# One more TensorE product after each token of the first two stages of a graph network kernel

## The edit

Behind each token of the first two stages for which TensorE has work it issues one more product, of 128 columns of ones (48 rows, bf16) with 512 columns of `sel` (48 rows, bf16), into all of bank 7. Nothing waits for it, it signals nothing, and its result isn't read. `WARM` names 7 tokens of a pass of the first stage and 17 of a pass of the second: 25 x 7 + 25 x 17 = 600 products.

```diff
         BARE = 6
+        WARM = steps_in("X4 X6 Y2 Y5 Z2 Z5 C3 X4' X6' Y2' Y5' Z2' Z5' E4 E6 E8 G6 L6")
...
+            def keep_warm(x_):
+
+                if x_ not in WARM:
+                    return
+                nc.tensor.matmul(bank[7][:, :], onesb[0:48, :], sel[:, 0:4, :].rearrange("p c e -> p (c e)"),
+                                 start=True, stop=True)
+
...
             def pass_p(i, k, q, four):
                 for x_ in ORDER_P:
                     kind, j, _ = x_
                     if kind in "XYZ":
                         dense(x_, steps_p(i, k, q, four))
                     elif (kind, j) == ("C", 3):
...
                         t.then_inc(cnt_summed, 1)
+                    keep_warm(x_)
...
             def pass_a(i, k, q):
                 n = i + 1
                 for x_ in ORDER_A:
...
                         t.then_inc(coef_turned, 1)
+                    keep_warm(x_)
```

## What the kernel has to compute

```python
h = relu(layernorm(x))
x = x + L0(h)        # per relation r of 5: (h @ Ws[r] + bs[r])[src], summed by dst, over its degree,
                     # concatenated and cut to 128 columns
h = relu(layernorm(x))
x = x + L1(h)        # twice: rgcn layer (16 relations from 8 bases, sums by dst,
                     # + x @ root + bias), layernorm with gain and shift, leaky relu
```

## Baseline

| | |
|---|---|
| median of 3 runs | 1764.05 us (1756.74 to 1766.07) |
| profiled execution | 1756.17 us, span 1754.3 us |
| PE busy in the span | 1363.2 us (78%) |
| DVE busy | 1254.6 us (72%) |
| ACT busy | 946.1 us (54%) |
| GpSimd (POOL) busy | 930.1 us (53%) |
| second stage, 600 to 820 us: PE, DVE, ACT, POOL busy | 160.04, 174.60, 188.00, 153.75 us of 220 |
| granted TensorE clock there, as a share of full speed | 0.81 |
| first stage, 200 to 350 us: PE, DVE, ACT, POOL busy | 90.98, 109.20, 81.33, 80.42 us of 150 |
| granted TensorE clock there | 0.75 |
| granted TensorE clock from 900 to 1300 us | 0.99 |

### One profiled run, no edit

The page is one execution under the profiler, slowest core; times in us unless marked ns, Lnnn a source line. Parts: engine busy times, 40 slices in busy tenths (PEclk is TensorE's granted clock), DMA queues, the critical chain, the costliest instruction groups (busy, mean ns, idle before and its releaser), DMA issues.

```text
span 1754.3 us, 27335 instructions
## 1 busy us (share of the span) xinstructions
PE 1363.2 (78%) x6282; PEld 853.2 (49%) x6282; DVE 1254.6 (72%) x3418; ACT 946.1 (54%) x3701; POOL 930.1 (53%) x892
## 2 busy tenths in 40 slices
PE   1666677377777777777769999999995988888985
PEld 1656566366666666666634554555542333333332
DVE  5777777677888888777747878878773565656664
ACT  1666666388888888888835555555551111221111
POOL 7554544666667766766332323223203466566664
PEclk9888888588888888888879999999996899999998
DMA  4345443355555555555322323233222122222221
GB/s 107 74 92 97 88 92 79 76 149 150 152 151 153 150 152 151 150 151 150 118 75 82 99 84 99 86 91 98 85 75 71 52 60 63 63 68 67 52 68 40
DMA packets 182962, 173.73 MB, mean 99 GB/s; under 512 B 45477, under 2 KB 150416, under 8 KB 182914
## 3 DMA queue, kind: packets, MB, share of 16 engines
q1 hardware_dynamic: 136514, 140.98, 28.1%
q0 software_dynamic: 46400, 32.22, 8.7%
HBM read 96.00 MB, written 77.05 MB: 99 GB/s over the span
## 4 chain that ended last, share of the span: by engine, by line
PE 44%; DVE 17%; issue 12%; ACT 11%; DMA 8%; POOL 4%; SPq 3%; DVEq 1%; POOLq 0%; ACTq 0%
PE bank L1015 18%; PE bank L874 7%; PE bank L890 6%; PE bank L1018 5%; DMA et5b<-in_et 5%; PE bank L879 4%; ACT sq_d L717 3%; DMA gat<-tab,nowidx 3%; POOL out L683 2%; ACT ne L726 2%; ACT nd L726 2%; POOL gat L652 2%; DVE st_d L1123 2%; ACT fd L738 2%; PE bank L884 1%
## 5 line engine op out<-in xcount | busy, mean ns | idle before, releaser
L1015 PE MATMUL bank<-scaled,wt 128*128 128x500 f32 x800 | 427.1, 627 | 17.0 <-DVE scaled L1349 17.0
L874 PE MATMUL bank<-ident,nd 125*128 125x125 f32 x1200 | 235.4, 332 | 198.3 <-DVE nd L1144 177.4
L534 POOL DMA_INDIRECT gat<-in_x,nowidx x200 | 255.3, 1276 | 137.4 <-DVE x1e L1311 84.8
L1349 DVE TENSOR_TENSOR scaled<-fe,bank 128x500 f32<-128x500 f32 x400 | 259.6, 670 | 75.1 <-PE bank L1018 60.3
L652 POOL DMA_INDIRECT gat<-tab,nowidx x200 | 243.8, 1219 | 91.9 <-issue 47.0
L874 PEld LDWEIGHTS bank<-ident,nd 125*128 125x128 f32 x1200 | 162.8, 169 | 249.3 <-DVE nd L1144 135.4
L717 ACT ACTIVATE sq_d<-bank 125x128 bf16<-125x128 f32 x800 | 208.5, 274 | 136.4 <-PE bank L890 136.4
L726 ACT ACTIVATE nd<-xin,mv_d 125x128 f32<-125x128 f32 x400 | 163.9, 482 | 107.0 <-DVE mv_d L1139 107.0
L738 ACT ACTIVATE fd<-bank,ln 128x500 f32<-128x500 f32 x200 | 151.8, 759 | 74.6 <-PE bank L874 72.8
L1149 DVE SCALAR_TENSOR_TENSOR zd<-fd 128x500 f32<-128x500 f32 x200 | 135.0, 675 | 73.4 <-ACT fd L738 72.8
L683 POOL DMA_INDIRECT out<-x1b,nowout x100 | 121.7, 1217 | 116.0 <-issue 109.7
(11 more groups left out here) (153 smaller groups left out, 2439.1 us busy)
## 6 DMA issues: line engine op xcount, KB each, us to landing
xin<-in_x SPq DMA_DIRECT2D x100, 250.0 KB
out<-outr SPq DMA_DIRECT2D x100, 250.0 KB
tab<-ne SPq DMA_DIRECT2D x50, 250.0 KB
tab<-ye SPq DMA_DIRECT2D x50, 250.0 KB
own_dram<-fo SPq DMA_DIRECT2D x50, 250.0 KB, 2.4
own<-own_dram SPq DMA_DIRECT2D x50, 250.0 KB, 5.5
dstb<-in_dst_ext SPq DMA_DIRECT2D x25, 250.5 KB, 4.4
et5b<-in_et SPq DMA_DIRECT2D x25, 250.0 KB, 8.9
```

The lines of the kernel that those rows point to most:

```text
L534: pool.indirect_dma_start(out=gat[:, q, j, :], out_offset=None, in_=x, in_offset=bass.IndirectOffsetOnAxis(ap=nowidx[:, q, j:j + 1], axis= ...
L874: t = nc.tensor.transpose(b[:, j * P:(j + 1) * P], rows[:, j, :], ident[0:P, 0:P])
L1015: nc.tensor.matmul(E1[:, 0:GE], wt[:, l, 1 + b, :], scaled[:, b % NS, :], start=(b == 0), stop=(b == B1 - 1)).then_inc(m_mm, 1)
L1349: v.tensor_tensor(scaled[:, b % NS, :], fe[:, q, :], coef_bank[b % NQ][:, 0:GE], ALU.mult).then_inc(m_sc, 1)
```

## Expected

No engine was taken to bound the kernel alone; in the second stage ACT and DVE are nearly full. Savings of -30 us, +8 us in the other groups and zero for the first stage gave -22 us: 1742 us, range 1705 to 1795.

## Timing with the edit

Change in run time: +5.9%.

The kernel with the products takes 1.0591 times the time of before, 95% interval 1.0495 to 1.0687: about 1865 us against 1760. Its runs were 1857.39, 1871.59, 1901.22 and 1901.86 us (median 1886.4); the ratio leaves out the upper two, whose mean clock was lower. The profiled execution took 1857.39 us, span 1855.6 us, 101.3 us more than before.

The account below looks back on a forecast made before the run.

Parts of the forecast that it names:

- The products would shorten the idle stretch so far that the clock stays up in 15 of 25 groups: Second stage: TensorE's idle stretch of 3.3 us becomes about 2.6, so the clock stays up in some 15 of 25 groups.
- The gross saving of 15 x 2.9 = 43.5 us: Second stage: some 15 groups each save about 2.9 us, before about 0.9 us for products; net -30 us.
- A product takes 0.42 us at half clock and 0.21 us at full: TensorE moves on 0.42 us after a 512-column product at half clock, read from the profile; 0.21 us at full clock, estimated.
- A pass pays about 0.9 us for the products: Second stage: a group that keeps its clock pays about 0.9 us for the products; the other 10 about 0.8 us each.
- strongest way to the slower side: Second stage: clock falls in every group, five products delay ACT, net 1 to 1.4 us each, about 1795 us; slower 0.34.
- The first stage counts as zero: First stage: it waits for transfers and GpSimd as well, so its added products were counted as zero.
- A pass without the fall saves 2.9 us: Second stage: a group whose clock stays up saves about 2.9 us on the path, the half-clock stretch before ACT.

## Looking back

### Why the prediction was wrong

**The main cause.** The kernel lost 101 us in the profiled execution because TensorE takes its work in order, and the added products stood between tokens (the entries of the order list that every engine follows) that other engines wait for. With them the chain of waits stays on TensorE for 16.7 of some 25.6 us of a second-stage pass (one run through that list), twelve added products among it, and the pass lasts 3.35 us longer; 25 of these are 83.8 us, the first stage adds 15.2 us and the rest 2.3 us. Two runs show that it is the place and not the amount: twelve such products behind the last token of each second-stage pass, in a stretch where TensorE had nothing else, 300 in all, left the time as it was (ratio 0.9983, 0.9959 to 1.0006), while products behind only four tokens of a pass that ran back to back at half clock, 100 in all, cost 43 us. The clock is not the cause of the second stage's loss: its mean there was 0.79 of full speed over 583.0 us before and 0.82 over 666.8 us after, which is some 240 us at half clock in either. What stays open is the size: products of 512 columns behind four tokens and of 64 columns behind all seventeen gave the same pass of 23.9 us, so the length of a pass isn't just the sum of what the products cost one by one.

**The products would shorten the idle stretch so far that the clock stays up in 15 of 25 groups: missed.** The forecast took the idle stretch of 3.3 us once in each pass to be what brings the clock down and expected the products to shorten it to 2.6 us. It became 1.91 us in one kind of pass and 1.83 us in the other, shorter than forecast, and the clock fell once in every pass all the same, as before. The gross saving of 15 x 2.9 = 43.5 us never came. The one observation it leaned on, an idle of 2.02 us that left the clock at full, doesn't carry over: in the changed kernel's first stage the clock fell after 1.24 us. The Trainium skill, "TensorE: Matmul & The Clock Gate", section "What's actually happening", gives the engine two levels, 1.2 GHz by default and 2.4 GHz when activity has released it; the rows agree, with 0.50 and 1.00 in nearly every stretch and 1.91 against 1.04 us for the same eight products.

**A product takes 0.42 us at half clock and 0.21 us at full: mis-sized.** A product between two tokens costs 0.46 us at full clock (tokens 0.89 us apart, before 0.43). At half clock it costs 0.67 us: four transposes and the next token start 641.90 and 643.46 us, 1.56 us apart, before 611.26 and 612.15 us, 0.89 us. The forecast took the time of one product from a place where it stood in front of products that overlapped it. It left out that the foreign product keeps the next token's weights from loading ahead: their load began 0.08 us ahead of the token's first product before, and with it after. With 64 columns in place of 512 a product still cost 0.28 us and the kernel was still 2.3% slower. The Trainium skill, "TensorE: Matmul & The Clock Gate", section "Architectural detail: the array is 16× 32×32, not 1× 128×128", says that the queue of TensorE "can pull LDWEIGHTS ahead of in-flight MATMULs"; the early load of before agrees with it. Why it came late behind an added product no run here tells.

**A pass pays about 0.9 us for the products: missed, the largest error.** The forecast counted the few products ahead of ACT's squares (with them it begins the layer norm of what TensorE has put into a bank) and let ACT and DVE absorb the others. Measured, the pass pays 3.35 us. Products behind the four tokens of the half-clock stretch alone cost 43 us (1.7 us a pass), above the 1 to 1.4 us that the forecast gave as its strongest way to the slower side; against a pass of before with as much time at half clock it was 1.2 us. Products behind the other thirteen tokens, at full clock for the most part, cost 38 us (1.5 us a pass; 2.0 us against a pass with as much time at half clock), and that half was in no version of the sum. TensorE was busy 16.1 us of a 22.2 us pass before (160.04 of 220 us), which looked like room; but the room was the one idle stretch of 3.3 us and a few short ones, and seventeen products of 0.46 us and more don't fit there, since order holds them behind their own tokens.

Two of these errors, the saving that never came and the price of a pass, each turn the sign alone. With the forecast's own 0.8 to 0.9 us a pass and no saving the sum is some 22 us slower; with its saving of 43.5 us and the measured 83.8 us it is 40 us slower.

**The first stage counts as zero: off by 15.2 us.** It waits for transfers in part (the chain from 150 to 175 us named the load of `et5b` for 21.4% before), and absorbed most: it paid 0.6 us a pass for seven products, which at 0.46 us each would be 3.2 us, an estimate. Without its products it ended at 317.7 us, before 318.1 us. Its clock went from 0.82 to 0.76 with the products, but that costs little there: with 64 columns in each product it was 0.71, and the stage ended at 320.6 us.

**A pass without the fall saves 2.9 us: not seen in any run.** The nearest rows are the two kinds of pass before: the one with 3.4 us less at half clock was 0.9 us shorter (21.72 against 22.65 us). With the products in the idle stretch the clock over the second stage was 0.83 against 0.79, and the stage lasted 587.3 us against 583.0; seven of its passes waited for the load of the next rows, which took 14.9% of the chain from 420 to 820 us and had no such share before. The forecast priced a faster TensorE without asking what the pass would wait for next.

### What to carry to other kernels

An instruction that nothing waits for isn't free on an engine that works in order: count it at every place where the next instruction is ready, at the spacing of starts with and without it, not at the duration of one. Filler belongs only where the engine is idle for longer than the filler, and even there a run should first show that the clock holds and that nothing else takes the time. A busy share of 73% says little on room; look at how the idle time is cut up. When parts of a change are tried one by one, compare their clocks too: here the parts added up although the clock of the second stage was 0.77 with the one and 0.85 with the other.

### What the runs showed of the hardware that was not expected

- The clock fell after shorter idle stretches of TensorE than one that had left it up: after 1.24 us in the first stage and 1.83 to 1.91 us in the second, in kernels with products, while 2.02 us left it at full in the kernel of before. The length of the last idle stretch alone doesn't tell.
- A 64-column product between two tokens cost 0.28 us, a 512-column one 0.46 us, and twelve 512-column ones in a row 0.23 us each, all at full clock.
- Different loads gave the same length of a second-stage pass: 23.9 us with 512 columns behind four tokens and with 64 columns behind all seventeen, against 22.2 us on average before and 25.6 us with 512 columns behind all. So the cost of two sets of places could add up (43 and 38 us, both together 81 us) without either being the price of the products in it. Why the pass takes these lengths no run tells.
